# Places of rows in the expert table: found for each block in the block stage, with a fixed region per expert

**Profiler page.** How to read it: one execution, slowest core, us unless ns; L and a number is a source line. 1 busy time by engine, 2 the same in 40 slices (tenths; PEclk the granted TensorE clock), 3 DMA queues, 4 the chain that set the end, 5 groups by cost and what they waited for, 6 DMA issues and landing times.

```text
span 2151.3 us, 39294 instructions
## 1 busy us (share of the span) xinstructions
PE 1635.7 (76%) x5309; PEld 972.2 (45%) x5309; DVE 1491.9 (69%) x3299; ACT 1203.3 (56%) x3458; POOL 1383.2 (64%) x1447
## 2 busy tenths in 40 slices
PE   5567657666666766657666899999999998998267
PEld 2233323333233333323333455555555556897167
DVE  7456546565565655656556899999999995776456
ACT  5657646565656656656565755555555554554034
POOL 3477757777777777777777577777777771000356
PEclk6699978888988888988888999999999999999589
DMA  6655595555555555555555576777777773114143
GB/s 204 210 155 153 157 233 163 157 148 155 155 152 156 150 154 157 151 157 151 153 153 153 165 204 201 204 203 201 204 202 205 204 195 73 40 50 84 42 133 86
DMA packets 294861, 337.43 MB, mean 157 GB/s; under 512 B 112888, under 2 KB 249228, under 8 KB 294187
## 3 DMA queue, kind: packets, MB, share of 16 engines
q0 software_dynamic: 66288, 176.71, 27.1%
q1 hardware_dynamic: 220322, 147.59, 26.2%
q10 hardware_dynamic: 8214, 12.72, 2.1%
HBM read 257.06 MB, written 84.04 MB: 159 GB/s over the span
## 4 chain that ended last, share of the span: by engine, by line
PE 38%; issue 22%; POOL 21%; DMA 9%; DVE 3%; ACT 3%; SPq 2%; POOLq 1%; DVEq 0%; ACTq 0%
PE ps L1263 18%; POOL X L493 11%; PE ps L1265 9%; POOL rows_by_src L502 8%; PE ps L1295 5%; DMA rows_by_src<-X,slot_to 4%; DMA X<-to_table 3%; PE ps L1357 1%; PE ps L1288 1%; DMA X<-h_rows,X 1%; PE ps L1368 1%; POOL rows_by_expert L552 1%; PE ps L1376 1%; ACT X L575 1%; ACT dist L610 0%
## 5 line engine op out<-in xcount | busy, mean ns | idle before, releaser
L1263 PE MATMUL ps<-X,PROH 128*128 128x512 f32 x1760 | 1009.3, 657 | 398.5 <-DMA X<-h_rows,X 377.2
L493 POOL DMA_INDIRECT X<-h_rows,X x880 | 844.7, 960 | 344.8 <-issue 216.6
L971 DVE TENSOR_TENSOR arena<-arena,ps 128x769 f32 x880 | 835.5, 949 | 5.9 <-PE ps L1265 3.8
L956 DVE TENSOR_TENSOR PROH<-X 128x256 f32<-128x256 f32 x880 | 377.4, 429 | 402.3 <-DMA X<-h_rows,X 273.8
L613 ACT ACTIVATE PROH<-dist,ones_m 128x128 f32<-128x128 f32 x880 | 353.4, 402 | 530.6 <-PE ps L1265 496.6
L1263 PEld LDWEIGHTS ps<-X,PROH 128*128 128x128 f32 x1760 | 346.1, 208 | 525.6 <-DMA X<-h_rows,X 261.4
L1265 PEld LDWEIGHTS ps<-PROH 128*128 128x128 f32 x1760 | 357.5, 204 | 492.3 <-issue 370.7
L1265 PE MATMUL ps<-PROH 128*128 128x257 f32 x1760 | 563.0, 403 | 9.0 <-DVE PROH L956 9.0
L502 POOL DMA_INDIRECT rows_by_src<-X,slot_to x416 | 422.2, 1015 | 129.4 <-issue 122.1
L610 ACT ACTIVATE dist<-iota_f,key_blk 128x128 f32<-128x128 f32 x440 | 176.7, 402 | 14.3
L610 ACT ACTIVATE dist<-iota_f,X 128x128 f32<-128x128 f32 x440 | 170.7, 388 | 2.5 <-DMA X<-rows_by_src 2.5
(11 more groups left out here) (218 smaller groups left out, 947.3 us busy)
## 6 DMA issues: line engine op xcount, KB each, us to landing
X<-rows_by_src SPq DMA_DIRECT2D x440, 129.0 KB
X<-in_edge_attr_dram SPq DMA_DIRECT2D x440, 128.0 KB
X<-h_rows,X POOLq DMA_INDIRECT x880, 3.0
rows_by_expert<-rows ACTq DMA_DIRECT2D x1, 7252.0 KB, 51.2
arena<-rows_by_expert SPq DMA_DIRECT2D x14, 518.0 KB, 3.9
X<-to_table SPq DMA_DIRECT2D x440, 3.0 KB
rows_by_src<-X,slot_to POOLq DMA_INDIRECT x416, 2.7
rows_by_src<-w_gnn SPq DMA_DIRECT2D x1, 3225.0 KB, 25.8
```

Of the source, the lines that this page charges most:

```text
L493: g.indirect_dma_start(out=Xv[:, u, at_:at_ + D], out_offset=None, in_=table_rows[:, :], in_offset=bass.IndirectOffsetOnAxis(ap=Xi[:, u, 2 ...
L956: v.tensor_tensor(PRv[:, u % RING, 0:D], Xv[:, u, 0:D], Xv[:, u, D:2 * D], ALU.mult).then_inc(prod_ready, 1)
L971: v.tensor_tensor(sums, sums, ps[u % RING][:, 0:SW], ALU.add).then_inc(summed, 1)
L1263: nc.tensor.matmul(acc[:, 0:512], OHv[:, u % RING, :], Xv[:, u, 0:2 * D], start=True, stop=True)
```

**Old kernel.**

| what | value |
|---|---|
| time, median of 3 | 2147.33 us |
| the profiled execution: its time, its span | 2153.05 us, 2151.3 us |
| busy in the span: PE, DVE, ACT, POOL | 76%, 69%, 56%, 64% |
| scatters of rows to the expert table (L552) | 25, first start 2020.1 us, last 2051.8 us |
| loads of rows from it (L419) | 14, start 2057.7 to 2124.0 us, 3.9 us to landing |
| pad fill of the whole table (L649, ACT's queue) | 7252 KB, issued 276.0 us, 51.2 us to landing |
| 25 small pads of another table at start-up (L317, SP's queue) | issued 29.9 to 50.2 us, 2.2 us to landing |
| rank products' nearest kin, the logits of a block (L1325) | 2 products, 0.37 us |

**Reference program.**

```python
H = layernorm(x)
# for each edge, both ways: [H[idx], E, H[idx] + E, H[idx] * E] @ W.T + b, averaged over the receiving node
h = leaky_relu(agg / max(cnt, 1)) + H
x = x + layernorm(h) * gamma + beta
xf = layernorm(x)
idx = argmax(xf @ router_w.T + router_b)                # one of 32 experts for each node
y = relu(relu(xf @ W1[idx] + b1[idx]) @ W2[idx] + b2[idx])
out = x + y
```

**Patch.** The table gets a region of fixed size for each expert (REG rows) and 128 spare rows, so a node's place is the region's base, plus the count of the expert's nodes in earlier blocks, plus the rank in its own block. All three are known in the block stage: TensorE forms the place from two products, one of them with a running sum that VectorE keeps; VectorE picks it by the one-hot row, and GpSimd scatters the block there. Pads are no longer written over the whole table: 128 pad rows go to each region's end, 12 regions by SyncE's queue, 12 by ScalarE's, 8 by GpSimd's. The expert stage takes each tile's first row from a register, one load per tile; tiles that no expert needs are read from the spare rows. TensorE runs 16 products whose results are not used ahead of the expert stage, where it ran 6.

```diff
+REG = (N // P + 2) * P
+SPARE = NX * REG
...
-        xs_dram = dram("rows_by_expert", (FT * P, XR))
+        xs_dram = dram("rows_by_expert", (SPARE + P, XR))
...
-        DEPTH = 6
+        DEPTH = 7
...
+        def pad_ends(eng, kind, e0, e1, signal):
+            for e in range(e0, e1, 4):
+                _, ends = nc.values_load_multi_w_load_instructions(
+                    ends_x[0:1, e:e + 4], engines=[kind], min_val=0, max_val=SPARE - P,
...
+                for row in ends:
+                    eng.dma_start(xs_dram[bass.ds(row, P), :].rearrange("(p a) w -> p (a w)", a=4),
+                                  pad_rows).then_inc(signal, 16)
...
 # SyncE, behind the block stage
+            sp.wait_ge(ends_known, 1)
+            pad_ends(sp, mybir.EngineType.SP, 0, 12, pads_out)
+            sp.wait_ge(xs_out, 16 * (NBLK + NX - 24))
+            sp.wait_ge(pads_out, 16 * (24 + 1))
+            sp.wait_ge(tiles_known, 1)
...
+                for s in range(ES):
+                    sp.dma_start(xt2[k % XB][:, s, :], xs_dram[bass.ds(row[s], P), :]).then_inc(xt_in[k % XB], 16)
...
 # GpSimd, block stage
+                if i >= 8:
+                    b = i - 8
...
+                    g.iota(node_id[:, b, :], pattern=[[1, 1]], base=b * P, channel_multiplier=1).then_inc(ids_ready, 1)
...
+                    g.wait_ge(place_known, b + 1)
+                    g.indirect_dma_start(
+                        out=xs_dram[:, :], out_offset=bass.IndirectOffsetOnAxis(ap=slot_xi[0:n, b:b + 1], axis=0),
+                        in_=S0[0:n, b, 0:XR], in_offset=None).then_inc(xs_out, 16)
+            g.wait_ge(ends_known, 1)
+            pad_ends(g, mybir.EngineType.Pool, 24, NX, xs_out)
...
 # ScalarE
-            a.wait_ge(pad_ready, 2)
-            a.dma_start(xs_dram.rearrange("(p g) w -> p g w", p=P),
-                        pad_row.rearrange("p (g w) -> p g w", g=1).broadcast_to([P, FT, XR])
-                        ).then_inc(xs_init, 16)
...
+            pad_ends(a, mybir.EngineType.Activation, 12, 24, pads_out)
...
 # VectorE, block stage
+            done(v.tensor_scalar(chosen_sum, iota_f[:, 0:NX], float(REG), ident[:, 0:1], ALU.mult, ALU.mult))
...
+                if has(i, 7):
...
+                    v.wait_ge(place_ready, b1_)
+                    v.scalar_tensor_tensor(spoiled, place_ps, 1.0, chosen, ALU.mult, ALU.mult,
+                                           accum_out=slot_x).then_inc(place_sum, 1)
+                    v.tensor_tensor(chosen_sum, chosen_sum, chosen, ALU.add).then_inc(sum_ready, 1)
+                    v.wait_ge(place_sum, b1_)
+                    v.tensor_copy(col(slot_xi, b), slot_x).then_inc(place_known, 1)
                 if has(i, 6):
...
+                        v.tensor_scalar(chosen, iota_f[:, 0:NX], eid, None, ALU.is_equal).then_inc(chosen_ready, 1)
...
 # TensorE, block stage
                 if has(i, 1):
                     pe.wait_ge(agg_read, i)
                     products(0, i - 1)
+                if has(i, 7):
+                    pe.wait_ge(chosen_ready, i - 6)
+                    nc.tensor.matmul(place_ps, before[:, :], chosen, start=True, stop=False)
+                    nc.tensor.matmul(place_ps, ones_m[:, :], chosen_sum, start=False, stop=True).then_inc(place_ready, 1)
...
             pe.wait_ge(all_sent, 1)
-            for i in range(6):
+            for i in range(16):
                 nc.tensor.matmul(f_o_ps[i % 3], ident[:, :], w_gnn[:, 0:D], start=True, stop=True)
```

More of the change, by code:

```diff
@@ L183, in gnn_ffn @@
         mi8 = rows[:, 448:456].bitcast(mybir.dt.uint32)
-        eid = rows[:, 460:460 + NBLK]
+        eid = rows[:, 460:461]
+        tile_no = rows[:, 461:462]
+        cols = rows[0:FT, 462:465]
+        cols_i = rows[0:FT, 465:467].bitcast(I32)
+        step_r = rows[:, 96:96 + NX]
         valid = rows[:, 490:491]
-        slot_x = rows[:, 500:500 + NBLK]
-        slot_xi = rows[:, 530:530 + NBLK].bitcast(I32)
+        slot_x = rows[:, 492:493]
+        slot_xi = rows[:, 532:532 + NBLK].bitcast(I32)
         ex = [rows[:, 560 + NX * i:560 + NX * (i + 1)] for i in range(8)]
[L189 to L195, removed]
+        ends_x = rows[0:1, 500:500 + NX].bitcast(I32)
+        tile_row = rows[0:1, 820:820 + FT].bitcast(I32)
+        tile_ei = rows[0:1, 940:940 + 2 * FT].bitcast(I32)
+        chosen, chosen_sum, spoiled = ex[6], ex[7], ex[5]
+        at_least, moved = w_gnn[0:FT, 0:NX], w_gnn[0:FT, NX:2 * NX]
+        pad_rows = w_gnn[0:P // 4, 2 * 6 * D - 4 * XR:]
         xt2 = [arena[:, i * ES * XR:(i + 1) * ES * XR].rearrange("p (s w) -> p s w", s=ES) for i in range(XB)]
@@ L204, in gnn_ffn @@
         b1T = rows[0:NH, 360:360 + NX]
-        pad_row = rows[:, 0:XR]
-        node_id = S0[:, :, XR - 1].bitcast(I32)
+        node_id = S0[:, :, XR - 1:XR].bitcast(I32)
         ps = [ctx.enter_context(nc.psum_tensor(f"ps{i}", [P, 1024], F32)) for i in range(4)]
@@ L222, in gnn_ffn @@
         init_out = sem("init_out")
-        xs_init = sem("xs_init")
         cmp_done = sem("cmp_done")
@@ L259, in gnn_ffn @@
         ffw_in = sem("ffw_in")
-        onehot_ready, ranks_ready = sem("onehot_ready"), sem("ranks_ready")
-        slots_x_ready, xs_out = sem("slots_x_ready"), sem("xs_out")
+        chosen_ready, place_ready = sem("chosen_ready"), sem("place_ready")
+        place_sum, place_known, xs_out = sem("place_sum"), sem("place_known"), sem("xs_out")
+        sum_ready = sem("sum_ready")
+        ends_known, pads_out = sem("ends_known"), sem("pads_out")
         xt_in = [sem(f"xt_in{i}") for i in range(XB)]
@@ L269, in gnn_ffn @@
         out_done = [sem(f"out_done{s}") for s in range(YG)]
+        place_ps = ps[3][:, 512 + 2 * NX:512 + 3 * NX]
+        sum_ps = ps[0][:, 0:NX]
+        col_ps = [ps[1][0:1, i * 64:i * 64 + FT] for i in range(3)]
         f_xT_ps = [banks[i][:, 0:2 * P] for i in range(3)]
@@ L289, in gnn_ffn @@
         block = ctx.enter_context(nc.Block())
+        def pad_ends(eng, kind, e0, e1, signal):
+            for e in range(e0, e1, 4):
+                _, ends = nc.values_load_multi_w_load_instructions(
+                    ends_x[0:1, e:e + 4], engines=[kind], min_val=0, max_val=SPARE - P,
+                    skip_runtime_bounds_check_because="a region's base and a count of at most N")
+                for row in ends:
+                    eng.dma_start(xs_dram[bass.ds(row, P), :].rearrange("(p a) w -> p (a w)", a=4),
+                                  pad_rows).then_inc(signal, 16)
         @block.sync
@@ L375, in _ @@
             sp.wait_ge(loop_done, 1)
-            sp.wait_ge(xs_init, 16)
             for r, v in ((bf_r, b_fwd), (bb_r, b_back), (ga_r, gamma), (be_r, beta), (rb_r, router_b)):
@@ L412, in _ @@
             rows_of(NBLK)
-            sp.wait_ge(xs_out, 16 * NBLK)
+            sp.wait_ge(pad_ready, 2)
+            sp.dma_start(xs_dram[SPARE:SPARE + P, :].rearrange("(p a) w -> p (a w)", a=4),
+                         pad_rows).then_inc(pads_out, 16)
+            sp.wait_ge(ends_known, 1)
[3 more added lines that the diff above has]
+            sp.wait_ge(tiles_known, 1)
             def load_rows(k):
+                _, row = nc.values_load_multi_w_load_instructions(
+                    tile_row[0:1, k * ES:(k + 1) * ES], engines=[mybir.EngineType.SP], min_val=0, max_val=SPARE,
+                    skip_runtime_bounds_check_because="clamped to the spare rows when computed")
                 if k >= XB:
@@ L418, in load_rows @@
                         sp.wait_ge(out_done[t % YG], 16 * (t // YG + 1))
-                sp.dma_start(xt2[k % XB], xs_dram[k * ES * P:(k + 1) * ES * P, :].rearrange("(s p) d -> p s d", p=P)
-                             ).then_inc(xt_in[k % XB], 16)
+                for s in range(ES):
+                    sp.dma_start(xt2[k % XB][:, s, :], xs_dram[bass.ds(row[s], P), :]).then_inc(xt_in[k % XB], 16)
             for k in range(GROUPS_X):
@@ L462, in _ @@
                 g.memset(arena[:, a0:min(a0 + SW, FROM_AT)], 0.0).then_inc(zeroed, 1)
-            g.memset(pad_row[:, 0:XR - 1], 0.0).then_inc(pad_ready, 1)
-            g.memset(pad_row[:, XR - 1:XR].bitcast(I32), 1 << 20).then_inc(pad_ready, 1)
             g.wait_ge(flag_known, 1)
@@ L538, in _ @@
             g.nop().then_inc(xb_ready, 1)
[L539 to L554, removed]
+            for i in range(NBLK + 8):
+                if i < NBLK:
+                    xb = arena[:, i * SW + 2 * D:i * SW + 3 * D]
+                    g.wait_ge(hx_in, 32 * (i + 1))
+                    g.tensor_tensor(xb, xb, be_r, ALU.add).then_inc(xb_ready, 1)
+                if i == NBLK + 1:
+                    g.wait_ge(agg_ready, NBLK)
+                    g.memset(pad_rows, 0.0).then_inc(pad_ready, 1)
+                    g.wait_ge(pad_ready, 1)
+                    g.memset(pad_rows.bitcast(I32).rearrange("p (a w) -> p a w", a=4)[:, :, XR - 1], 1 << 20
+                             ).then_inc(pad_ready, 1)
+                if i >= 8:
```

(75 more changed lines are left out.)

**Predicted.** Bounds taken: a serial gap before the experts, VectorE and TensorE nearly level in the block stage, transfers pacing the edge passes during the fill. -39 + 15 - 16 = -40 us gave 2107, put at 2109 us for small waits; range 2095 to 2124.

**Outcome.** The kernel now needs 1.1% less time.

The changed kernel takes 2124.45 us (2120.99 to 2127.4, 4 runs) against 2147.19 us (2146.61 to 2149.34, 4 runs): ratio 0.9885, 95% interval 0.9868 to 0.9903, so 22.7 us faster. In a second comparison it took 2124.24 us against 2155.17 us, ratio 0.9862 (0.9842 to 0.9883), so 30.9 us faster: the changed kernel repeats within 0.3 us, and the kernel before stands 8 us higher there. The forecast was 2109 us, a gain of 38 us, with a range of 2095 to 2124; the median of 2124.45 us lies at the upper end of that range, 0.45 us past it.

A forecast was written before the change was run, and what follows sets the result against it.

The forecast's parts named there:

- The gap would shrink from 61 to about 22 us: Between last expert's number and first expert product: place arithmetic and 24 of 25 scatters leave, so 39 us less.
- The other terms of the gap: Beside the pads: about 2 us last place, 1.5 us sums and ends, about 6 us registers and first row loads.
- VectorE would lose 0.6 us a turn, 15 us in all: Block stage: four short operations add 0.85 us a turn, less 0.29 us of slack; 15 us over 25 turns.
- TensorE's rank products: Block stage: two products per turn, about 0.37 us, expected to hide under VectorE's longer turn.
- counted as slack: Block stage: 0.29 us of VectorE's 7.23 us turn, a wait not its own chain, subtracted from the added 0.85 us.
- Leaving out the fill would return 16 us: Edge passes: without the row table's pad fill, VectorE's 23 missing instructions at 1.4 per us return 16 us.
- The row loads, one per tile, would stay hidden: Expert stage: SyncE's 56 issues at some 0.8 us should stay hidden under tiles of 1.3 us.
- The way to the other side: Block stage rival: TensorE-VectorE round trip adds 2.5 us a turn, 62 us in all, about 2155 us; slower given 0.04.

**Why the prediction was right in its direction and too high in its gain.**

The main cause of the result is the shorter gap between the last expert's number and the first product of the expert stage: 61.5 us before, 32.6 us after, 29.0 us less. By the chains that ended last, the work on the places took 19.7 us of it before and 3.8 after, and the 37.6 us of the 25 scatters with the landing of the last gave way to 24.3 us of pads, 13.3 us less; the row loads took 4.2 and 4.5 us. A run shows that the scatters would fill the gap again: with all 25 put behind the last place, each with the write of its node numbers, the first row load came 19.6 us later relative to the regions' ends, and the kernel took 2143.13 us, ratio 0.9943 in place of 0.9862. No run puts the place arithmetic back alone; its part is read from the chains. Beside the gap, leaving out the fill gave 11.8 us in the first pair of traces, and the block stage took 15.0 us back.

- **The gap would shrink from 61 to about 22 us.** This is the step that failed: it shrank to 32.6. The term that was mis-sized is the pads, put at 12 of one queue times 0.81 us and 2.2 us to land, 11.9 us; they took 24.3. The sum looked at one queue's issue and left out that the pads of all three queues, 32 of 129.5 KB or 4.24 MB, share the same DMA engines. These were 97% busy at about 200 GB/s, and 4.24 MB at that rate is 21 us; in 11.9 us it would have asked for 357 GB/s. The 0.81 us are themselves a little short, as 25 starts have 24 distances of 0.85 us. And the row that they came from could have warned: while the start-up pads of the kernel before left on one queue, about as large each, the engines were already 62% busy, at 139 GB/s (28 to 53 us). With twice the bytes in the same number of pads the stretch was 46.1 us; with one hardware queue in place of two it was 24.6 us; read from 128 partitions in place of 32 it was 21.7 us. So the bytes count, and a second hardware queue brought nothing. The Trainium skill, DMA: Bandwidth & Descriptors, Issuing engines are not separate DMA queues, says that transfers started by ScalarE, SyncE or GpSimd "will ultimately run on the same 16 DMA engines and interleave with each other"; the 24.6 and 24.3 us agree. The other terms of the gap were 9.5 us in the forecast and 8.3 measured (3.8 to the first pad, 4.5 from the first row load to the first product).
- **VectorE would lose 0.6 us a turn, 15 us in all.** Both numbers came out, in part by luck. The turn went from 7.23 to 7.84 us, and VectorE is what sets it: with three of its instructions taken out of the turn, and TensorE's rank products left in, the turn was 7.57 us and VectorE began to wait for TensorE. So the rank products did hide, with some 0.27 us to spare. But the four operations lengthened their stretch by 0.68 us and not 0.85, and of the 0.29 us of wait that were counted as slack only 0.08 went: 0.21 us are still idle before the place is picked, and the profile names no cause for it. The two misses cancel. Up to the last block's messages the longer turn makes 10.7 us. Another 4.3 us came in the last turns, in which the pipeline empties and each step waits for the one before: place product, VectorE, logits, VectorE again. They took 3.43 us each (1999.01 to 2002.44), where before the last two logits stood 2.34 us apart (1997.18 to 1999.52). The forecast spread 0.6 us over all 25 turns and came to the same 15 us without having seen these, which is luck as well. GpSimd's scatters have no part in the turn: with none in the loop it was 7.83 us.
- **Leaving out the fill would return 16 us.** Right: putting it back cost 17.3 us (2141.57 against 2124.24 us on one chip), and the last sum of the edge passes moved by 17.1 us. In the first pair of traces the difference was 11.8 us.
- **The row loads, one per tile, would stay hidden.** Right: the expert stage took 89.4 us before and 89.6 after.
- **The way to the other side**, each turn bound to a round trip between the engines and 2.5 us longer, did not come about in the loop: the turn grew by 0.61 us. Only the last turns show such a round trip, in the 4.3 us above.

Together: -16 + 15 - 39 were forecast, -11.8 + 15.0 - 29.0 came about in the first pair of traces. Of the 14 us between them 10 are the gap, where the pads' 12 are partly made up by the other terms, and 4 the fill.

**What to carry to other kernels.**

When transfers leave on several queues at once, add up their bytes and divide by the rate that the DMA share allows before counting issues: here 4.24 MB at about 200 GB/s made the stretch, and not 12 issues of 0.81 us. The issue of a pad took 1.3 to 1.5 us at the median, and 2.3 us with twice the bytes, where a pad at start-up took 0.32; such issues stood beside a DMA share of 0.97. Work moved from a serial gap into a pipelined loop costs what it adds to the engine that the loop is nearest to, here VectorE: 0.68 us of added work made the turn 0.61 us longer, and an idle time without a named cause, here 0.29 us, was no slack to count on. It costs again in the turns in which the pipeline empties. A bulk write under a stage that seems to be bound by something else can still hold it up: its price is read from the instructions that the neighbouring engines miss while it runs.

**What the runs showed of the hardware beside that.**

The 16 products ahead of the expert stage wait for GpSimd's last pad to be issued and for VectorE's work on the list of tiles (its line L1176 released them at 2013.74 us), not for the rows. By windows of TensorE after (stretch, length, busy, granted clock, DMA share, GB/s):

```profile
2022.00:2025.00 3.00, 0.34 (x2) 1.00 0.97 200
2025.00:2028.00 3.00, 0.00 (x0) 0.82 0.95 198
2028.00:2031.00 3.00, 0.00 (x0) 0.50 0.79 167
...
2036.00:2038.00 2.00, 1.81 (x8) 0.50 0.77 208
```

The products ran from 2013.7 to about 2022 us and the granted clock reached 1.00 (2.4 GHz); TensorE then stood idle, and the clock was back at 0.50 (1.2 GHz) from 2028 us on. The first products of the expert stage ran at that level: eight instructions took 2.08 us after, and 2.08 us before. In this kernel the products come too early to serve the stage behind them. With the 25 scatters put behind the last place they came late enough: there they ran until 2053.4 us with a granted clock of 1.00 in their last 1.4 us, and the same eight instructions behind them took 0.89 us. In the chain of that run (start, duration, what):

```profile
2053.38 0.89 PE ps L1385 x8
```
